# Idle products, a spread q projection and an exchanged order in the last stages of a decoder kernel

## The chip, the cores and the metric

The kernel runs as one program on one core of a Trainium2 chip. The metric is the device time of one execution in microseconds (us). The core has five engines with queues of their own: PE (TensorE, matrix products), DVE (VectorE), ACT (ScalarE), POOL (GpSimd) and SP (SyncE, DMA). They wait for each other through semaphores. TensorE's clock is granted at one of two levels, 2.4 GHz (1.00 in the profile) and 1.2 GHz (0.50).

## The reference

Two decoder layers over 16 batches of 128 tokens with 128 features, all in float32, each part followed by a layer norm over the sum with its input:

```python
x = _layernorm(x + _L0_attn_ref(x, ...))        # causal attention, 16 heads of 64
x = _layernorm(x + _L0_xattn_ref(ctx_1024, x))  # alignment by dynamic time warping
x = _layernorm(x + _L0_ffn_ref(x, ...))         # 8 experts, top 2, capacity 512
x = _layernorm(x + _L1_attn_ref(x, ...))        # plain attention, 32 heads of 32
x = _layernorm(x + _L1_xattn_ref(x, ctx_1024, ctx_1024, ...))  # rope attention, 16 heads of 8
x = _layernorm(x + _L1_ffn_ref(x, ...))         # gated recurrence over the batches
```

The last two parts are:

```python
# _L1_xattn_ref
q = rope(query @ Wq.T + bq); k = rope(key @ Wk.T + bk); v = value @ Wv.T + bv
attn = softmax(einsum('bqhd,bkhd->bhqk', q * 8 ** -0.5, k))
return einsum('bhqk,bkhd->bqhd', attn, v).reshape(B, Sq, 128) @ Wo.T + bo
# _L1_ffn_ref: a scan over the 16 batches
def step(c, xt):
    ft = sigmoid(xt @ wf.T + c @ uf.T + bf); it = sigmoid(xt @ wi.T + c @ ui.T + bi)
    gt = tanh(xt @ wc.T + c @ uc.T + bc)
    return ft * c + it * gt, None
h = tanh(einsum('tbi,oi->tbo', x, wo) + c_final @ uo.T + bo)
```

## The kernel before

The program runs its parts as stages one behind the other, with a barrier of all engines between them: setup, causal attention, alignment, experts, plain attention, and the stage called rope, which holds the second layer's cross attention, its layer norm, the gated recurrence and the last layer norm. The causal and plain stages come from one function, `attention_stage`. At its end PE runs eight products of the identity with 512 columns of constants into a score bank, L328 and L329; nobody reads them.

In `rope_stage` every engine walks the same loop, batches b and in each four slots g, one slot for four heads; t = 4b + g numbers the slots. A batch's work is spread over several turns of the loop. In slots 0 and 2 PE makes the scores of two slots ahead (`scores`, L1464; tile `psc`, four banks): in slot 0 those of slots 2 and 3, in slot 2 those of slots 0 and 1 of the next batch. DVE reduces the maximum of each (`negmax`, L1613), ACT exponentiates with row sums (`prob`, L1540), DVE divides (`share`, L1599, and `prob`, L1602), PE transposes the four heads (`ppt`, L1512), ACT copies them out in slots 0 to 2 (`probT`, L1570) and DVE in slot 3 (L1641), and PE multiplies them with v one slot later (`po`, L1503). `po` gathers a batch over four slots; DVE copies it to `oT` (L1608) in slot 0 of the next batch, between its division of slot 0 and its reduce for slot 2. `ppt` is one bank: the transposes of a slot wait until the last slot's copy is out.

Between these PE runs the items of a list (`items_of`, L1345) that share two banks `pmm` in turn: `xt` (four transposes of x, L1441, for a quad of four batches), `qa` and `qb` (the quad's two q products of 512 columns, L1446), `y` (the output product, L1449, read by DVE at L1620), `rt` (the transpose of the batch's normalised x, L1452) and `ra`, `rb` (the three gates, L1458 and L1460). An item waits until the item two places ahead in the list has been moved out of its bank. `xt`, `qa` and `qb` all stand in one batch, two before the quad's first; ACT moves `xt`, DVE turns `qa` and `qb` into `qr` (L1632) and adds them to `qT` (L1646). DVE updates the recurrent state `c` (L1653 to L1658), POOL makes `kT` (L1709), `v` (L1715), the residual (L1721) and the first layer norm's scaling (L1724 to L1731). The loop starts at batch -2 with the first quad.

Behind the loop stands the last part: `outputs(c)` (L1474) begins the output of a chunk of four batches in a score bank, one product of one row (L1477) and four products with `wo` (L1483), for chunks 0 to 2 in the three slots of batch 16 and for chunk 3 behind the loop. When the last state is there, 16 products with `uo` (L1523) finish the four chunks; ACT takes the tanh, DVE (chunks 0 and 2) and POOL (1 and 3) add x, and DVE computes the statistics and the factors of the last layer norm, first for chunks 0 and 1, then for 2 and 3.

Of the kernel before, what the change touches and what calls it, by code (L numbers as in the profile page):

```python
# [14 lines left out]
P = 128  # L15
NB = 16
# [72 lines left out]
def attention_stage(nc, kind, x_all, xin_all, consts, weights, meanwhile=None):  # L89
# [39 lines left out]
    with ExitStack() as ctx:  # L129
# [89 lines left out]
        with nc.Block() as block:  # L219
# [6 lines left out]
            def _(pe):  # L226
# [101 lines left out]
                for _ in range(8):  # L328
                    pe.matmul(psc[0][:, :], consts["ident"], consts["f32"][:, 0:SPAN], start=True, stop=True)  # L329
# [1010 lines left out]
def rope_stage(nc, x_all, consts, weights, recurrent, out):  # L1340
    G, dh = 4, 8
    LAST = NB + 3
    WIDE = 4 * 136

    def items_of(b):  # L1345
        quad = (b + 2) // 4 if (b + 2) % 4 == 0 and 0 <= b + 2 < NB else None
        early, late = [[] for _ in range(4)], [[] for _ in range(4)]
        if quad is not None:
            early[0].append(("xt", quad))
        if 0 <= b - 1 < NB:  # L1350
            late[1].append(("y", b - 1))
        if quad is not None:
            late[1].append(("qa", quad))
        if 0 <= b - 2 < NB:
            early[2].append(("rt", b - 2))
            late[2].append(("ra", b - 2))
        if quad is not None:
            early[3].append(("qb", quad))
        if 0 <= b - 2 < NB:
            late[3].append(("rb", b - 2))  # L1360
# [3 lines left out]
    for b in range(-2, LAST):  # L1364
# [5 lines left out]
    with ExitStack() as ctx:  # L1370
# [51 lines left out]
        with nc.Block() as block:  # L1422
# [8 lines left out]
            def _(pe):  # L1431
# [53 lines left out]

                for b in range(-2, LAST):
                    early, late = items_of(b)
                    for g in range(G):
                        t = b * G + g
# [3 lines left out]
                        for k, i in early[g]:  # L1493
                            item(k, i)
                        bv, gv = b - (g == 0), (g - 1) % G
# [32 lines left out]
            def _(act):  # L1528
                act.preload_act_table(ACT.Exp)

                for b in range(-2, LAST):
                    quad = (b + 2) // 4 if (b + 2) % 4 == 0 and 0 <= b + 2 < NB else None
                    for g in range(G):
# [15 lines left out]
                        if g == 0 and quad is not None:  # L1549
# [40 lines left out]
            def _(dve):  # L1590
# [3 lines left out]
                for b in range(-2, LAST):  # L1594
# [482 lines left out]
```

## Time and profile before

| | us |
|---|---|
| three runs, median (lowest to highest) | 1222.55 (1219.38 to 1223.46) |
| profiled execution, its own time | 1224.45 |
| its span in the profile | 1222.3 |
| PE busy in the span | 974.4 (80%) |
| DVE busy | 740.0 (61%) |
| ACT busy | 701.2 (57%) |
| POOL busy | 353.4 (29%) |
| mean granted clock of TensorE | 0.902 |

The causal stage ends near 293 us, the alignment fills the stretch to about 450, experts that to about 665, the plain stage ends near 1006, and rope fills the rest. A busy share is an average over stages with different limits. An instruction's time includes its tail, which lies beside the next one; the chain of waits gives the part that counts. The clock is a mean over the stretch that a row covers.

### The profile page before, as it was taken

Reading aid. Unit: us, or ns where it says so; the run is one execution under the profiler, and the core shown is the slowest. Engines: PE = TensorE matmul, PEld = TensorE weight load, DVE = VectorE, ACT = ScalarE, POOL = GpSimd, SP = SyncE. Lnnn points to the kernel's source line nnn. Section 1 sums busy time; section 2 is a strip of 40 time slices with the busy share of each in tenths; the row PEclk is TensorE's granted clock in tenths of the full one; section 3 lists DMA queues with packets and bytes.
Section 4 is the critical chain, followed back from the end, with each engine's and each line's share of the span. In section 5 each row is a group of like instructions: output and inputs, shape, how many; then the busy total and the mean of one; then the engine's idle time right before and its main releaser. Section 6 shows DMA issues by size and latency. Waiting matters only on the chain. (4 is left out here: it accounts for less than half of the span.)

```text
span 1222.3 us, 25580 instructions
## 1 busy us (share of the span) xinstructions
PE 974.4 (80%) x7974; PEld 723.8 (59%) x7974; DVE 740.0 (61%) x1858; ACT 701.2 (57%) x2722; POOL 353.4 (29%) x789
## 2 busy tenths in 40 slices
PE   3999999998400045999995999999999977888885
PEld 2777777776200044777774777777777743445454
DVE  3554555453786677334344577777777744688873
ACT  3766766674500031111112899999999945788873
POOL 2123333321000019000000044544444451455451
PEclk9999999999755556999997899999999995899997
DMA  5500000000431210000000000000000000000000
GB/s 198 138 2 1 0 0 0 0 1 1 82 71 21 69 57 13 1 1 1 0 0 0 2 2 2 0 0 0 0 0 0 2 1 1 1 2 2 1 1 35
DMA packets 23843, 21.58 MB, mean 18 GB/s; under 512 B 5056, under 2 KB 21600, under 8 KB 23104
## 3 DMA queue, kind: packets, MB, share of 16 engines
q1 hardware_dynamic: 17728, 16.82, 5.2%
q10 hardware_dynamic: 6048, 3.95, 1.7%
q8 instruction: 33, 0.54, 0.2%
q14 instruction: 34, 0.28, 0.1%
HBM read 16.54 MB, written 4.22 MB: 17 GB/s over the span
## 5 line engine op out<-in xcount | busy, mean ns | idle before, releaser
L375 ACT ACTIVATE plain_prob<-plain_psc,plain_negmax 128x128 f32<-128x128 f32 x512 | 183.4, 397 | 0.0
L375 ACT ACTIVATION_READ_ACCUMULATOR plain_prob<-plain_psc,plain_negmax 128x1 f32 x512 | 122.1, 238 | 0.0
L1177 ACT ACTIVATE moe_act<-moe_a 128x512 f32<-128x512 f32 x48 | 28.7, 597 | 148.0 <-PE moe_g L1118 148.0
L413 DVE TENSOR_REDUCE plain_negmax<-plain_psc 128x4 f32<-128x512 f32 x128 | 87.7, 686 | 13.5 <-PE plain_psc L245 13.2
L1540 ACT ACTIVATE rope_prob<-rope_psc,rope_negmax 128x128 f32<-128x128 f32 x256 | 90.5, 378 | 9.0 <-DVE rope_negmax L1613 7.4
L405 DVE TENSOR_TENSOR plain_prob<-plain_prob,plain_share 128x512 f32<-128x512 f32 x128 | 91.1, 712 | 4.4
L375 ACT ACTIVATE causal_prob<-causal_psc,causal_negmax 128x128 f32<-128x128 f32 x256 | 91.1, 386 | 1.6 <-DVE causal_negmax L413 1.6
L387 ACT ACTIVATE plain_probT<-plain_ppt 128x512 f32<-128x512 f32 x128 | 78.6, 614 | 18.7 <-PE plain_ppt L321 18.5
L321 PE MATMUL plain_ppt<-const_f_sb,plain_prob 128*128 128x128 f32 x512 | 84.3, 287 | 0.2
L387 ACT ACTIVATE causal_probT<-causal_ppt 128x512 f32<-128x512 f32 x64 | 38.9, 607 | 64.5 <-PE causal_ppt L321 64.5
L267 PE MATMUL plain_pmm<-plain_xT,w_L_attn_w_qkv 128*128 128x128 f32 x512 | 73.4, 289 | 1.5 <-ACT plain_xT L339 1.5
L245 PE MATMUL plain_psc<-plain_kT,plain_qT 32*128 32x128 f32 x1024 | 74.5, 284 | 0.0
L413 DVE TENSOR_REDUCE causal_negmax<-causal_psc 128x4 f32<-128x512 f32 x64 | 43.9, 687 | 48.9 <-PE causal_psc L245 48.9
L267 PE MATMUL causal_pmm<-causal_xT,w_L_attn_w_qkv 128*128 128x128 f32 x512 | 69.0, 285 | 0.5 <-DVE causal_xT L348 0.5
L321 PEld LDWEIGHTS plain_ppt<-const_f_sb,plain_prob 128*128 128x128 f32 x512 | 53.9, 141 | 26.0 <-issue 19.8
L245 PEld LDWEIGHTS plain_psc<-plain_kT,plain_qT 32*128 32x128 f32 x1024 | 62.3, 187 | 10.7 <-issue 10.6
L267 PEld LDWEIGHTS plain_pmm<-plain_xT,w_L_attn_w_qkv 128*128 128x128 f32 x512 | 65.1, 199 | 5.9 <-ACT plain_xT L339 1.1
L1205 DVE SCALAR_TENSOR_TENSOR moe_z<-moe_down,moe_gate,moe_z 128x128 f32 (+1 forms) x112 | 32.2, 345 | 58.1 <-PE moe_down L1135 58.1
L267 PEld LDWEIGHTS causal_pmm<-causal_xT,w_L_attn_w_qkv 128*128 128x128 f32 x512 | 64.4, 198 | 4.3 <-DVE causal_xT L348 0.8
L1135 PE MATMUL moe_down<-proj_last,moe_h 64*128 64x128 f32 x256 | 62.1, 322 | 0.0
L1133 PE MATMUL moe_down<-proj_first,moe_h 128*128 128x128 f32 x256 | 61.0, 320 | 0.0
L944 ACT ACTIVATE dtw_away<-dtw_away 128x512 f32<-128x512 f32 x4 | 2.5, 630 | 100.1 <-DVE dtw_away L969 100.1
(360 smaller groups left out, 2477.5 us busy)
## 6 DMA issues: line engine op xcount, KB each, us to landing
w_L_ffn_c_fc<-in_L_ffn_c_fc_dram SPq DMA_DIRECT2D x1, 1536.0 KB, 10.9
w_L_attn_w_qkv<-in_L_attn_w_qkv_dram SPq DMA_DIRECT2D x1, 1536.0 KB, 6.5
x_all<-in_x_dram SPq DMA_DIRECT2D x4, 256.0 KB, 7.0
w_L_attn_w_qkv<-in_L_attn_w_qkv_dram SPq DMA_DIRECT2D x1, 1024.0 KB, 9.6
ctx_all<-in_ctx_dram SPq DMA_DIRECT2D x1, 1024.0 KB, 5.1
ctxT_all<-in_ctx_T_dram SPq DMA_DIRECT2D x1, 1024.0 KB, 7.0
dist_dram<-dtw_a SPq DMA_DIRECT2D x8, 128.0 KB, 2.5
out_dram<-x_all SPq DMA_DIRECT2D x4, 256.0 KB, 2.0
```

The source lines that it names most:

```text
L245: mm = pe.matmul(s[:, n * P:(n + 1) * P], qT[p][r:r + dh, c * P:(c + 1) * P], kT[p][r:r + dh, c * P:(c + 1) * P], start=not causal, stop=T ...
L267: mm = pe.matmul(m[:, n * P:(n + 1) * P], weights["wqkv"][:, first + n * P:first + (n + 1) * P], xT[p][:, :], start=True, stop=True)
L321: mm = pe.transpose(ppt[:, n * P:(n + 1) * P], prob[g % 2][:, n * P:(n + 1) * P], consts["ident"])
L375: ins = act.activation(prob[ge % 2][:, n * P:(n + 1) * P], psc[ge % 4][:, n * P:(n + 1) * P], ACT.Exp, bias=negmax[:, ge % 4, n:n + 1], ac ...
L387: act.activation(probT[g % 2][:, :], ppt[:, :], ACT.Copy)\
L405: dve.tensor_tensor(pr, pr, spread(share[:, g % 4, :], [P, 4, P]), op=ALU.mult)\
L413: dve.tensor_reduce(negmax[:, gm % 4, :], psc[gm % 4][:, :].rearrange("p (h k) -> p h k", h=4), AX.X, ALU.max, negate=True).then_inc(max_r ...
L1133: pe.matmul(down[e][:, cols], h[p][e][:, cols], first, start=True, stop=False)
L1135: mm = pe.matmul(down[e][:, cols], h[p][2][64 * e:64 * e + 64, cols], last, start=False, stop=True)
L1177: act.activation(act_a[u][:, :], up[u][0][:, :], ACT.Silu)\
L1205: dve.scalar_tensor_tensor(zb, down[e][:, m * D:(m + 1) * D], gate2[:, bass.ds(b * N_EXP + 2 * before + e, 1)], base, ALU.mult, ALU.add).t ...
L1540: ins = act.activation(prob[ge % 2][:, n * P:(n + 1) * P], psc[ge][:, n * P:(n + 1) * P], ACT.Exp, bias=negmax[:, ge, n:n + 1], accum_out= ...
```

## The change

- The idle products at an attention stage's end become 4 after the causal stage and 11 after the plain one.
- Rope's loop starts at batch -4. A quad's `xt` stands in slot 1 of the batch four before the quad (b % 4 == 0), ahead of that slot's other work; `qa` in slot 3 of the same batch; `qb` in slot 3 of the next one. DVE's two turns of q come in slot 0 of the next two batches, its addition in slot 0 of the third as before.
- PE runs one idle product ahead of the first `qa` and three at the start of batch -2.
- In every slot the transposes to `ppt` stand ahead of the product with v.
- `outputs(0)` and `outputs(1)` come behind the slots of batch 16, `outputs(2)` behind the loop, `outputs(3)` between the second and the third chunk's products with `uo`.
- DVE's last part runs in the order sums(0), stats(0), sums(2), stats(1), combine(0), stats(2), refine(0), stats(3), combine(1), refine(1), with the same instructions.

```diff
-                for _ in range(8):
+                for _ in range({"causal": 4, "plain": 11}[kind]):
                     pe.matmul(psc[0][:, :], consts["ident"], consts["f32"][:, 0:SPAN], start=True, stop=True)
...
-    LAST = NB + 3
+    FIRST_BODY, LAST = -4, NB + 3
...
-        quad = (b + 2) // 4 if (b + 2) % 4 == 0 and 0 <= b + 2 < NB else None
+        quad = (b + 4) // 4 if b % 4 == 0 and b + 4 < NB else None
+        late_quad = (b + 3) // 4 if b % 4 == 1 and b + 3 < NB else None
         early, late = [[] for _ in range(4)], [[] for _ in range(4)]
         if quad is not None:
-            early[0].append(("xt", quad))
+            early[1].append(("xt", quad))
         if 0 <= b - 1 < NB:
             late[1].append(("y", b - 1))
-        if quad is not None:
-            late[1].append(("qa", quad))
         if 0 <= b - 2 < NB:
             early[2].append(("rt", b - 2))
             late[2].append(("ra", b - 2))
+            late[3].append(("rb", b - 2))
         if quad is not None:
-            early[3].append(("qb", quad))
-        if 0 <= b - 2 < NB:
-            late[3].append(("rb", b - 2))
+            late[3].append(("qa", quad))
+        if late_quad is not None:
+            late[3].append(("qb", late_quad))
...
+                def keep_busy(times):
+                    for _ in range(times):
+                        pe.matmul(psc[0][:, :], consts["ident"], consts["f32"][:, 0:SPAN], start=True, stop=True)
+
+                for b in range(FIRST_BODY, LAST):
                     early, late = items_of(b)
+                    if b == -2:
+                        keep_busy(3)
                     for g in range(G):
+                        if b == -4 and g == 3:
+                            keep_busy(1)
...
                         for k, i in early[g]:
                             item(k, i)
+                        if 0 <= b < NB:
+                            pe.wait_ge(norm_ready, t + 1)
+                            wait(pe, probT_ready, t)
+                            for n in range(4):
+                                mm = pe.transpose(ppt[:, n * P:(n + 1) * P], prob[g % 2][:, n * P:(n + 1) * P],
+                                                  consts["ident"])
+                            mm.then_inc(prob_turned, 1)
                         bv, gv = b - (g == 0), (g - 1) % G
...
                             mm.then_inc(pv_made, 1)
-                        if 0 <= b < NB:
-                            pe.wait_ge(norm_ready, t + 1)
-                            wait(pe, probT_ready, t)
-                            for n in range(4):
-                                mm = pe.transpose(ppt[:, n * P:(n + 1) * P], prob[g % 2][:, n * P:(n + 1) * P],
-                                                  consts["ident"])
-                            mm.then_inc(prob_turned, 1)
                         for k, i in late[g]:
                             item(k, i)
-                        if b == NB and g < 3:
-                            outputs(g)
-                outputs(3)
+                    if b == NB:
+                        outputs(0)
+                        outputs(1)
+                outputs(2)
                 pe.wait_ge(c_ready, NB + 1)
                 for c in range(4):
+                    if c == 2:
+                        outputs(3)
...
-                        if quad is not None and g in (2, 3):
-                            k, n = (("qa", 0), ("qb", 1))[g - 2]
+                        if g == 0 and b % 4 in (1, 2) and b - b % 4 + 4 < NB:
+                            n, quad = b % 4 - 1, b // 4 + 1
+                            k = ("qa", "qb")[n]
...
+                sums(0)
+                stats(0)
+                sums(2)
+                stats(1)
+                combine(0)
+                stats(2)
+                refine(0)
+                stats(3)
+                combine(1)
+                refine(1)
```

`combine(h)` is the part of the old loop from the aggregates to the variance, `refine(h)` the part from the rough root to the shift.

## Rows read from the trace of the kernel before

**Rows 1.** Windows of 30 us in rope: stretch, busy us (instructions), clock, DMA.
```profile
1020.00:1050.00 30.00, 26.29 (x137) 12.62 (x135) 16.09 (x35) 18.80 (x86) 5.51 (x13) 0.50 0.00 1
1080.00:1110.00 30.00, 25.51 (x212) 14.74 (x210) 25.18 (x61) 24.16 (x112) 13.44 (x32) 1.00 0.01 2
```

**Rows 2.** Chain of waits in rope: start, us, what.
```profile
1028.96 2.01 PE rope_psc L1471 x4
...
1041.54 2.01 PE rope_psc L1471 x4
...
1057.46 1.06 PE rope_psc L1471 x4
...
1076.39 1.06 PE rope_psc L1471 x4
...
1085.95 1.06 PE rope_psc L1471 x4
...
1091.33 0.86 PE rope_pmm L1446 x2
...
1098.80 1.06 PE rope_psc L1471 x4
```

**Rows 3.** Timeline of an ordinary batch: start, us, instruction, idle time before it.
```profile
1077.87 0.29 DVE L1608 COPY rope_oT<-rope_po 128x128 f32<-128x128 f32 x1 [0.39 <-PE rope_po L1503]
...
1078.88 0.69 DVE L1602 TENSOR_TENSOR rope_prob<-rope_prob,rope_share 128x512 f32<-128x512 f32 x1
...
1079.17 0.43 PE L1503 MATMUL rope_po<-rope_probT,rope_v 128*32 128x128 f32 x8 [0.78 <-ACT rope_probT L1570]
...
1079.63 0.66 PE L1512 MATMUL rope_ppt<-const_f_sb,rope_prob 128*128 128x128 f32 x4
...
1080.93 1.13 PE L1471 MATMUL rope_psc<-rope_kT,rope_qT 32*128 32x512 f32 x4 [0.42 <-issue]
```

**Rows 4.** Timeline at the ends of the causal and the plain stage.
```profile
285.56 7.03 PE L329 MATMUL causal_psc<-const_f_sb 128*128 128x512 f32 x16
...
289.54 0.40 POOL L463 TENSOR_TENSOR x_all<-causal_zt,causal_rs 128x128 f32<-128x128 f32 x1
...
293.50 1.28 ACT L635 ACT_TABLE_LOAD   x1 [11.40 <-PEq L36]
...
996.43 7.03 PE L329 MATMUL plain_psc<-const_f_sb 128*128 128x512 f32 x16
```

**Rows 5.** Timeline of rope's first instructions and first softmax.
```profile
1007.58 1.12 POOL L1702 MEMSET rope_v<- 128x544 f32 x2 [1.29 <-POOLq L36]
...
1014.96 1.14 PE L1471 MATMUL rope_psc<-rope_kT,rope_qT 32*128 32x512 f32 x8 [1.65 <-DVE rope_qT L1646]
...
1019.34 1.11 PE L1512 MATMUL rope_ppt<-const_f_sb,rope_prob 128*128 128x128 f32 x4 [3.24 <-DVE rope_prob L1602]
```

**Rows 6.** Timeline of a batch that also makes a quad of q.
```profile
1086.94 0.66 PE L1441 MATMUL rope_pmm<-const_f_sb,x_all 128*128 128x128 f32 x4
...
1088.81 1.04 POOL L1709 TENSOR_TENSOR rope_kT<-kT_all,const_f_sb 128x512 f32<-128x512 f32 x1
...
1089.03 1.37 DVE L1602 TENSOR_TENSOR rope_prob<-rope_prob,rope_share 128x512 f32<-128x512 f32 x1
...
1090.45 0.66 PE L1512 MATMUL rope_ppt<-const_f_sb,rope_prob 128*128 128x128 f32 x4 [0.71 <-DVE rope_prob L1602]
```

**Rows 7.** Windows of 2 us in the plain stage's end and in rope.
```profile
990.00:992.00 2.00, 1.29 (x20) 0.69 (x20) 0.35 (x1) 0.60 (x1) 0.00 (x0) 1.00 0.04 8
992.00:994.00 2.00, 1.09 (x12) 0.95 (x5) 1.07 (x3) 0.00 (x0) 0.40 (x2) 0.70 0.00 0
994.00:996.00 2.00, 2.00 (x12) 2.00 (x11) 0.00 (x0) 0.00 (x0) 1.57 (x6) 0.50 0.00 0
996.00:998.00 2.00, 2.00 (x8) 1.20 (x8) 0.77 (x3) 0.00 (x0) 0.90 (x4) 0.95 0.00 0
1170.00:1172.00 2.00, 1.19 (x17) 0.71 (x14) 1.85 (x5) 1.47 (x7) 1.73 (x4) 1.00 0.00 0
```

**Rows 8.** Timeline of the last part: the first product of outputs(2).
```profile
1195.85 2.07 PE L1477 MATMUL rope_psc<-rows,const_f_sb 1*128 1x512 f32 x2
```

More of the change, by code:

```diff
@@ L1356, in items_of @@
             late[2].append(("ra", b - 2))
+            late[3].append(("rb", b - 2))
         if quad is not None:
-            early[3].append(("qb", quad))
-        if 0 <= b - 2 < NB:
-            late[3].append(("rb", b - 2))
+            late[3].append(("qa", quad))
+        if late_quad is not None:
+            late[3].append(("qb", late_quad))
         return early, late
     order = []
-    for b in range(-2, LAST):
+    for b in range(FIRST_BODY, LAST):
         early, late = items_of(b)
@@ L1484, in outputs @@
                                   recurrent["wo"], start=False, stop=False, skip_group_check=True)
-                for b in range(-2, LAST):
+                def keep_busy(times):
+                    for _ in range(times):
+                        pe.matmul(psc[0][:, :], consts["ident"], consts["f32"][:, 0:SPAN], start=True, stop=True)
+                for b in range(FIRST_BODY, LAST):
                     early, late = items_of(b)
+                    if b == -2:
+                        keep_busy(3)
                     for g in range(G):
+                        if b == -4 and g == 3:
+                            keep_busy(1)
                         t = b * G + g
@@ L1529, in _ @@
                 act.preload_act_table(ACT.Exp)
-                for b in range(-2, LAST):
-                    quad = (b + 2) // 4 if (b + 2) % 4 == 0 and 0 <= b + 2 < NB else None
+                for b in range(FIRST_BODY, LAST):
+                    quad = (b + 4) // 4 if b % 4 == 0 and b + 4 < NB else None
                     for g in range(G):
@@ L1548, in _ @@
                                            bias=recurrent["bias"][2]).then_inc(moved["rb"], 1)
-                        if g == 0 and quad is not None:
+                        if g == 1 and quad is not None:
                             act.wait_ge(made["xt"], quad + 1)
@@ L1592, in _ @@
                    .then_inc(c_ready, 1)
-                for b in range(-2, LAST):
+                for b in range(FIRST_BODY, LAST):
                     for g in range(G):
@@ L1614, in _ @@
                                               AX.X, ALU.max, negate=True).then_inc(max_ready, 1)
-                        quad = (b + 2) // 4 if (b + 2) % 4 == 0 and 0 <= b + 2 < NB else None
                         if g == 2 and 0 <= b - 1 < NB:
@@ L1674, in stats, with combine, refine @@
                         dve.bn_stats(last_st[:, b, :], last_z[:, b * D:(b + 1) * D]).then_inc(last_stats, 1)
-                for h in range(2):
-                    bs = slice(8 * h, 8 * h + 8)
-                    sums(2 * h)
-                    stats(2 * h)
-                    stats(2 * h + 1)
+                def combine(h):
                     for b in range(8 * h, 8 * h + 8):
-                        dve.wait_ge(last_stats, 8 * h + b % 8 + 1)
+                        dve.wait_ge(last_stats, b + 1)
                         dve.bn_aggr(last_mv[:, b, :], last_st[:, b, :]).then_inc(last_aggr, 1)
                     dve.wait_ge(last_aggr, 8 * h + 8)
+                    bs = slice(8 * h, 8 * h + 8)
                     link(dve.tensor_scalar(var[:, bs], last_mv[:, bs, 1], 1e-5, None, ALU.add))
+                def refine(h):
+                    bs = slice(8 * h, 8 * h + 8)
                     dve.wait_ge(rough_ready, h + 1)
```

## The prediction, made before the changed kernel had run

> **What bounds the kernel now.** Read the 30 us windows first. TensorE (PE) is busy for most of every stage, but its granted clock differs between its two levels, 2.4 GHz (1.00) and 1.2 GHz (0.50): in the last stage (rope) it is 0.50 from 1020 to 1050 us and 1.00 from 1080 to 1110 at about the same busy time [rows 1]. The chain of waits, read at the score products (L1471) of heads' groups 2 and 3, which open a batch, gives the price: at 0.50 they come at 1028.96 and 1041.54, a batch of 12.6 us; at 1.00 at 1076.39, 1085.95 and 1098.80: 9.56 us for an ordinary batch, 12.85 us for one that also makes a quad of q [rows 2]. So the stretch at 0.50 costs some 3 us a batch and a quad 3.3 us.
>
> The timeline of an ordinary batch at 1.00 shows what turns the loop. Call the start of that score product by the chain (1076.39) zero. PE makes them until 1.06, then the product with v of the last slot (`po`, L1503). DVE sits idle 0.39 us for it, copies `oT` at 1.48, then reduces the next maximum and normalises slot 1 at 2.49; only after that can PE transpose slot 1, at 3.24. PE fills the time with the transposes of slot 0 (L1512, right behind `po`) and slot 0's product with v (2.78), so that its longest idle piece there is 0.78 us [rows 2, 3]. DVE works nearly without a break from `oT` on; `po` is a link of the loop, slot 0's transposes are not.
>
> **The change part by part.** *Idle products.* A 512-column one takes 0.88 us (7.03 for 8; 16 records) [rows 4]. After the causal stage there are 4 less: PE ends near 289.1 instead of 292.6, and POOL's last write (289.94) ends the stage, as it does ahead of rope, where POOL's own first work at 1007.58 follows 1.29 us of idle time [rows 4, 5]. By that the next stage starts at 291.2 instead of 293.50, a gain of up to 2.3. Price from the other side: PE then idles 2.1 us instead of 0.95, and if the clock falls there the next stage starts slow, 3.4 us at the lower level, 1.7 lost, perhaps twice. I take -1 (bounds -2.3, +1). The 3 more after the plain stage end at 996.43+7.03+2.6=1006.1, under POOL's end (1007.58-1.29=1006.29): no cost; without that cover it would be 2.6.
>
> *Prologue of rope.* PE waited 1.65 us for `qT` ahead of the first scores at 1014.96 [rows 5], behind two q products at the lower clock that began near 1009.5. At the higher clock one takes 0.86 [rows 2]; `qT` is then ready near 1012.9, but the 3 idle products hold PE until 1009.5+1.7+2.6=1013.9. Scores start there: -1.1 (bounds -2, 0). Behind them PE still waits 3.2 us for the first softmax [rows 5], so I expect the clock to fall there even so.
>
> *Cold first batches.* With transposes ahead of `po`, ACT copies `ppt` while PE runs `po` (0.66 us at the lower clock); PE then leaves no gap. The clock comes back in this trace after PE ran full-width products without a gap (from 993 on, back at 996.2) [rows 7]. q's products now sit in batch 0 and 1, so I let it rise near the end of batch 0, not at 1050.8. From the first scores to batch 3's the run of before took 42.5 us (1014.96 to 1057.46). After: the filling batch, 14.0 before (1014.96 to 1028.96), 14.5 now that it holds a q product; two batches at 9.9, less 1.3 for the six recurrent products (0.22 each) that batch 1 has not, plus 1.4 for the rest of the quad, plus 3.4 for one fall of the clock (below): 37.8. So -5 (bounds -10, 0) [rows 2, 5].
>
> *q over three batches.* A quad cost 3.3 us. The four transposes now fall into the gap of slot 1: nothing. The two q products (0.86 each on the chain [rows 2]) stand between the last slot and the next scores, where PE is late: 1.7. DVE's three operations (0.7 each) move into slot 0 behind the reduce, ahead of slot 1's share: 0.0 to 0.6 each, taken 0.5 in all. 2.2 instead of 3.3, and rather more than two quads of them: -1.6 (bounds -6, +1).
>
> *Transposes ahead of `po`, in every slot.* In slot 0 it pushes `po` back by the 0.59 us of four transposes (0.66 with the tail), and with it `oT`, the reduce and slot 1's normalise: from 2.49 to 3.08. The quad batch of before is the same experiment: there four transposes of x stand ahead of `po`; normalise starts 3.08 after the scores (1085.95), 0.22 us after POOL's `kT` product, and takes 1.37 us instead of 0.69; slot 1's transposes come at 4.50 [rows 3, 6]. So they come at 3.83 or, if `kT` blocks, at 4.50. Slot 0's `po` follows them now (0.59, then 0.4), then y (a quarter of q's columns, 0.22), then the next scores: 5.0 or 5.7, against 4.54 [rows 3]. The reduce that reads these started 0.4 us after them: that slack takes up most of the first. In slot 3 transposes come up to 0.3 us earlier, but PE is itself late there and gives nothing back. So an ordinary batch costs +0.1 to +0.75; taken 0.4, over the 12 batches from 3 to 14: +4.8. The Trainium skill (SBUF — State Buffer, "Who interferes with whom") says that a DVE instruction with two SBUF inputs and a GpSimd one that reads SBUF exclude each other, and that the first to start keeps the ports. The 1.37 us agrees; by that rule the upper end, +9, holds as long as `kT` starts first.
>
> *What that does to the clock.* Between slot 3's `po` (ends 2.0) and slot 1's transposes PE now has nothing: 1.8 us, or 2.5 if blocked, where before 0.98 us of work lay in the same time. Where did the clock fall at such density? At 992.8 (0.70 as the mean of 2 us), after 1.29 us busy of 2 (transposes and `po` as here) and a pause; it held at 1170 to 1172 with 1.19, which has fuller stretches on both sides [rows 7]. The new slots 0 and 1 are thinner than that place: 1.0 us of work in the 3.5 us after the scores. I expect the clock to fall there in most batches and to return in the dense second half. The shortest low stretch lasted from 992.8 to 996.2, 3.4 us, the longest in this stage over 30 [rows 1, 7]; in a batch whose second half is dense I take 6.8. PE's work takes nearly twice as long in it (1.11 against 0.66 us for four transposes with their tail [rows 3, 5]) and lies on the loop's path behind slot 1, so 3.4 us are lost each time. The batches 4, 8 and 12 have x's transposes in the gap; of the other nine I let seven fall: +23.8 (bounds 0, +41 for all twelve).
>
> *The end.* Before, outputs(2) (2.07 us for its first product, some 2.0 for the others, at the lower clock [rows 8]) stood ahead of batch 14's last gate, and y(15) behind outputs(0). Both go: the last gates come some 5.5 us earlier. Back come outputs(2) ahead of the last 16 products (+0.9 beyond the wait for c) and outputs(3) in their midst, 2.2 us, for which the sum of chunk 2, now ahead of the statistics of chunk 1, waits on DVE. DVE's interleaving saves about 1 us. Net -3 (bounds -6, +1).
>
> Sum: -1 -1.1 -5 -1.6 +4.8 +23.8 -3 = +16.9. Against the profiled execution's 1224.45 us (span 1222.3) that is 1241.4; its runs have a median 1.9 lower, so 1239.
>
> **The rivals.** (a) *The clock holds in the loop* (chance 0.33). For it: none of the 12 batches after 1057 lost it, and I judge a gap that no row shows. Against: the fall at 992.8. Then +23.8 is missing: 1215.6; with the order at +0.1 and the end at -6, 1209. Range 1204 to 1218. This is the other side; it decides as soon as fewer than two batches lose the clock. The Trainium skill (TensorE: Matmul & The Clock Gate, "Why this matters for your kernels") warns only of idle gaps between bursts longer than these; by that rule the time is this rival's. (b) *The parts cancel* (0.10): two or three falls (+7 to +10) or `kT` blocking in every batch (+9) against the gains: 1219 to 1226. (c) *Every batch falls* (0.12): 41 instead of 23.8, +17: 1256, with 14 us batches: up to 1262. For it: the gap stands in each of them. (d) The idle products do nothing at all for rope's scores, since the clock falls in the first softmax anyway: that costs my sum the 1.1 of the prologue only, and lies inside the cases above.
>
> **How the numbers follow.** My forecast, falls in some half to three quarters of the batches (0.45, own range 1227 to 1250), gives 1239. With (a) at 0.33, (b) 0.10, (c) 0.12 the range that leaves out 2 in 10 is 1207 to 1257. No change means within 0.3% (3.7 us), what a measurement of this kernel can tell. Faster 0.35, same 0.09, slower 0.56.
>
> **What would show it.** The granted clock from 1050 to 1180: well under 1.00 if I am right, 1.00 if (a) is. Slot 1's transposes 3.8 to 4.5 us after the scores' start, with a PE wait for DVE's normalise of 1.8 to 2.5 us. Normalise means near 1.37 in slot 1 if `kT` blocks. Quad batches within 2.5 us of ordinary ones. The alignment stage's first ACT load 2.3 us earlier. Scores of batch 0 about 1 us earlier relative to rope's start. I am wrong if PE's longer gap leaves the clock alone, or if DVE gets to slot 1 without waiting for `po`.

## The result and the profile after

The changed kernel takes 1261.95 us (median of 4 runs, 1260.22 to 1266.05), the kernel before 1220.97 (4 runs): ratio 1.0356, 95% interval 1.0313 to 1.0399. It is slower, as forecast, but by 41 us and not by 17, and it lies above the range. The profiled execution took 1260.91 us, 36.5 more than the 1224.45 of before. Here and below, the ratios leave out slow runs, those more than 1.5% above the fastest of their kernel (two of e1's five, and one of 1287.46 us of the kernel before), and the medians count them.

The chain of waits places these 36.5 us. First the q products (L1447) and the score products (L1472) in it: start, us, what.

```profile
1008.19 1.11 PE rope_psc L1472 x8
...
1021.58 2.01 PE rope_pmm L1447 x2
1023.58 2.00 PE rope_psc L1472 x4
...
1037.95 2.01 PE rope_pmm L1447 x2
1039.96 2.01 PE rope_psc L1472 x4
...
1056.56 1.06 PE rope_psc L1472 x4
...
1070.12 1.06 PE rope_psc L1472 x4
...
1080.20 0.86 PE rope_pmm L1447 x2
1081.06 1.06 PE rope_psc L1472 x4
...
1095.60 1.06 PE rope_psc L1472 x4
...
1201.24 1.06 PE rope_psc L1472 x4
...
1214.26 1.06 PE rope_psc L1472 x4
```

1008.19 is the first score product, 1023.58, 1039.96 and 1056.56 open batches 1, 2 and 3, 1214.26 opens batch 15. From the first scores to batch 3's the run took 48.4 us where before it took 42.5 [rows 2, 5]; from there to batch 15's, twelve batches, which I call the loop, 157.7 us (13.1 each) against 120.7 (10.06 each, quads included); from batch 15's scores to the end 44.5 against 44.1. Ahead of rope and in its prologue it is the other way:

```profile
284.71 3.60 PE L329 MATMUL causal_psc<-const_f_sb 128*128 128x512 f32 x8
...
288.68 0.40 POOL L463 TENSOR_TENSOR x_all<-causal_zt,causal_rs 128x128 f32<-128x128 f32 x1
...
290.23 1.28 ACT L635 ACT_TABLE_LOAD   x1 [8.97 <-PEq L36]
...
1001.69 1.12 POOL L1725 MEMSET rope_v<- 128x544 f32 x2 [1.29 <-POOLq L36]
```

Rope starts 5.9 us earlier (1001.69 against 1007.58 [rows 5]), and its first scores stand 6.43 us behind its start instead of 7.38. Sum: -5.9 -1.0 +6.0 +37.0 +0.4 = +36.5.

The granted clock says what sort of time this is. Windows of 30 us of the same trace: stretch, TensorE (PE) busy us (instructions), clock.

```profile
1020.00:1050.00 30.00, 24.56 (x108) 0.50 0.00 1
1050.00:1080.00 30.00, 26.34 (x185) 0.79 0.00 1
1080.00:1110.00 30.00, 25.04 (x152) 0.77 0.00 1
1110.00:1140.00 30.00, 23.70 (x175) 0.85 0.01 2
1140.00:1170.00 30.00, 25.10 (x148) 0.73 0.00 1
1170.00:1200.00 30.00, 26.35 (x171) 0.74 0.00 1
```

Before, the clock was 1.00 in all of the loop; the window from batch 3's scores to batch 15's, in the trace of the kernel before:

```profile
1057.40:1178.10 120.70, 101.78 (x869) 1.00 0.01 2
```

The clock has two levels, so a mean of 0.77 over 30 us is 13.8 us at 0.50. PE's busy time barely differs from the 25.51 us of 1080 to 1110 before: busy time shows nothing of the loss. The loop holds ten low stretches of 3.4 to 10.2 us, 68.3 us at 0.50 together. Here is one of them, in batch 5, in windows of 2 us.

```profile
1086.00:1088.00 2.00, 2.00 (x14) 0.68 0.00 0
1088.00:1090.00 2.00, 2.00 (x9) 0.50 0.00 0
1090.00:1092.00 2.00, 2.00 (x15) 0.50 0.00 0
1092.00:1094.00 2.00, 2.00 (x17) 0.61 0.00 0
1094.00:1096.00 2.00, 2.00 (x12) 1.00 0.00 0
```

The clock is low while PE is wholly busy: the row with the low clock is the dense second half of the batch, and the cause stands ahead of it. The timeline of slots 0 and 1 of batch 14 shows it: start, us, instruction, idle time before it.

```profile
1201.17 1.13 PE L1472 MATMUL rope_psc<-rope_kT,rope_qT 32*128 32x512 f32 x4
...
1202.23 0.66 PE L1508 MATMUL rope_ppt<-const_f_sb,rope_prob 128*128 128x128 f32 x4
...
1202.71 1.04 POOL L1732 TENSOR_TENSOR rope_kT<-kT_all,const_f_sb 128x512 f32<-128x512 f32 x1
...
1202.82 0.43 PE L1519 MATMUL rope_po<-rope_probT,rope_v 128*32 128x128 f32 x8
...
1203.31 0.29 DVE L1620 COPY rope_oT<-rope_po 128x128 f32<-128x128 f32 x1 [1.52 <-PE rope_po L1519]
...
1204.32 0.69 DVE L1614 TENSOR_TENSOR rope_prob<-rope_prob,rope_share 128x512 f32<-128x512 f32 x1
...
1205.06 0.66 PE L1508 MATMUL rope_ppt<-const_f_sb,rope_prob 128*128 128x128 f32 x4 [1.82 <-DVE rope_prob L1614]
```

`po` follows slot 0's transposes, DVE waits 1.52 us for it (0.39 before [rows 3]), and PE then has nothing for 1.82 us. Slot 1's transposes come 3.9 us after the scores.

So it is in batches 12 to 14. In the other seven batches with a fall (3, 5, 6, 7, 9, 10, 11) a turn or the addition of q, which the change puts in DVE's slot 0, stands ahead of slot 1's normalise as well. The gap is then 2.42 to 2.58 us, and the transposes come 4.5 to 4.65 us after the scores. Timeline of batch 5, ahead of the stretch shown above:

```profile
1083.93 0.74 DVE L1644 SCALAR_TENSOR_TENSOR rope_qr<-rope_pmm,columns,const_f_sb 128x512 f32<-128x512 f32 x1
...
1084.79 0.69 DVE L1614 TENSOR_TENSOR rope_prob<-rope_prob,rope_share 128x512 f32<-128x512 f32 x1
...
1085.54 0.66 PE L1508 MATMUL rope_ppt<-const_f_sb,rope_prob 128*128 128x128 f32 x4 [2.48 <-DVE rope_prob L1614]
```

The first batches are lost in the same way. The first softmax leaves PE idle for 3.24 us as before; the clock falls in this wait, at 1011.6, and stays at 0.50 for 44 us (34 before). Timeline of PE in batches 0 and 1:

```profile
1012.50 1.12 PE L1508 MATMUL rope_ppt<-const_f_sb,rope_prob 128*128 128x128 f32 x4 [3.24 <-DVE rope_prob L1614]
...
1029.70 1.12 PE L1508 MATMUL rope_ppt<-const_f_sb,rope_prob 128*128 128x128 f32 x4 [2.48 <-DVE rope_prob L1614]
```

The other two batches at 0.50, 1 and 2, have 2.48 us of nothing ahead of slot 1's transposes each.

### The profile page after: what moved, and what is told of

It reads as the page before. It is cut to its first block and busy times, and to the rows that moved or that the text cites. A ratio compares the mean times of both kernels' runs of the same rounds, so it can differ in the third digit from the quotient of the medians.

```text
span 1258.8 us, 25561 instructions
## 1 busy us (share of the span) xinstructions
PE 1005.8 (80%) x7949; PEld 740.2 (59%) x7980; DVE 731.1 (58%) x1858; ACT 704.6 (56%) x2722; POOL 347.2 (28%) x789
## 5 line engine op out<-in xcount | busy, mean ns | idle before, releaser
L1508 PE MATMUL rope_ppt<-const_f_sb,rope_prob 128*128 128x128 f32 x256 | 55.0, 354 | 36.6 <-DVE rope_prob L1614 36.4
L1508 PEld LDWEIGHTS rope_ppt<-const_f_sb,rope_prob 128*128 128x128 f32 x256 | 39.5, 182 | 59.4 <-DVE rope_prob L1614 49.3
```

## The experiments

Each experiment has its own ratio to the kernel before, whose median in the four groups of runs was 1217.6, 1217.7, 1216.6 and 1222.1 us. The stretches are read from each kernel's one trace like those above (score products and granted clock). A trace shows one execution, which need not be like the median: it is the fastest of its kernel's runs in e1 (1211.58 us), e5 (1237.29), e6 (1209.81) and e10 (1204.94), and the slowest in e2 (1262.75) and e9 (1237.10).

| kernel | median us | ratio (95%) | to batch 3 | loop | us at 0.50 in loop |
|---|---|---|---|---|---|
| before (its own profile) | 1220.97 | 1 | 42.4 | 120.7 | 0 |
| changed | 1261.95 | 1.0356 (1.0313-1.0399) | 48.4 | 157.7 | 68.3 |
| e1 order back | 1229.51 | 1.0113 (1.0047-1.0179) | 41.4 | 125.2 | 13.7 |
| e2 order alone | 1259.23 | 1.0331 (1.0262-1.0399) | 48.5 | 163.0 | 81.9 |
| e3 changed, two idle products a batch | 1229.46 | 1.0100 (1.0033-1.0167) | 37.3 | 136.3 | 6.8 |
| e4 slot 0's order alone | 1240.20 | 1.0191 (1.0130-1.0252) | 42.9 | 136.5 | 30.7 |
| e5 changed, slot 0 back | 1244.02 | 1.0243 (1.0202-1.0284) | 44.3 | 137.5 | 37.5 |
| e6 spread of q alone | 1219.06 | 1.0030 (0.9999-1.0062) | 34.4 | 123.9 | 13.7 |
| e7 end alone | 1227.96 | 1.0106 (1.0029-1.0184) | 42.5 | 125.0 | 13.7 |
| e8 before, cold start filled | 1216.08 | 0.9981 (0.9956-1.0006) | 39.4 | 126.9 | 17.1 |
| e9 changed, one idle product a batch | 1234.20 | 1.0152 (1.0113-1.0192) | 39.2 | 141.5 | 23.9 |
| e10 e8 and a small one a batch | 1213.72 | 0.9962 (0.9926-0.9998) | 37.7 | 120.8 | 0 |
| e11 e1, the clock held | 1211.48 | 0.9979 (0.9944-1.0014) | 33.7 | 119.9 | 0 |
| e12 idle counts alone | 1221.98 | 1.0038 (0.9997-1.0078) | 45.0 | 123.7 | 13.7 |
| e13 changed, cold start filled | 1263.72 | 1.0365 (1.0318-1.0412) | 45.5 | 167.1 | 92.2 |
| e14 spread of q, the clock held | 1208.85 | 0.9905 (0.9872-0.9939) | 35.4 | 119.9 | 0 |

**e1: the order back.** The block "wait for normalise, four transposes" goes behind the product with v again, in all slots of the changed kernel.

```diff
-                        if 0 <= b < NB:
-                            pe.wait_ge(norm_ready, t + 1)
...
-                            mm.then_inc(prob_turned, 1)
                         bv, gv = b - (g == 0), (g - 1) % G
                         if 0 <= bv < NB:
...
                             mm.then_inc(pv_made, 1)
+                        if 0 <= b < NB:
+                            pe.wait_ge(norm_ready, t + 1)
...
+                            mm.then_inc(prob_turned, 1)
```

> The changed kernel with the product with v (po) ahead of the slot's transposes (ppt) again, in all four slots; q over three batches, the idle products and the new end stay. Theory (the order costs the time, through the granted clock: it opens a stretch without work ahead of slot 1's transposes, and TensorE drops to 0.50 there in most batches): an ordinary batch goes back to about 9.6 us at a granted clock of 1.00 over most of 1050 to 1170 us, and the time falls to 1205 to 1222 us, 40 us or more under the changed kernel. Rival one (the spread of q, which puts no full batch of recurrent and q work together, or the end costs most): 1240 us or more, with batches of 12 to 13 us still. Rival two (only a part of the 37 us lost in the loop is the order's): 1222 to 1240, with some falls left.

1229.51 us: some 30 of the 41 us come back, less than my theory's 40, which is rival two. The five runs spread from 1211.58 us at a mean clock of 0.913 to 1232.80 at 0.891. The trace, with two falls of the clock in the loop, is that of the fastest; what the others lost, and where, no trace shows.

**e2: the order alone.** The diff of e1 read backwards, on the kernel before.

> The kernel before with only the order changed: the slot's transposes ahead of the product with v, in all four slots. Theory (the order alone makes the loss through the clock): 1250 to 1265 us, the twelve batches from batch 3 on take 145 us or more instead of 120.7, and the granted clock in 1060 to 1180 us lies near 0.8 instead of 1.00. Rival (the order needs the spread of q beside it, since a quad's products made one dense batch in four): 1222 to 1240 us. Rival two (the order costs nothing by itself): 1219 to 1224.

1259.23 us: the order alone makes the loss. Eleven of its twelve batches have a fall, and the gap ahead of slot 1's transposes is 1.82 us in nine of the twelve. Windows of its loop, PE only:

```profile
1060.00:1090.00 30.00, 25.96 (x165) 0.75 0.01 1
1090.00:1120.00 30.00, 24.73 (x163) 0.78 0.00 1
```

It also lengthens the first three batches, from 42.4 to 48.5 us, by itself.

**e3: the gap filled.** In the changed kernel, behind slot 0's product with v:

```diff
+    if g == 0 and 0 <= b < NB:
+        for _ in range(2):
+            pe.matmul(psc[0][:, :], consts["ident"], consts["f32"][:, 0:SPAN], start=True, stop=True)
```

> The changed kernel, nothing left out, with two idle products of 512 columns added in slot 0 of every batch, behind its product with v: they write a bank of PSUM that the next scores overwrite, and fill the stretch in which TensorE waits for slot 1's normalise (1.82 us in batch 14). If the clock is the cause (theory), more work on TensorE makes the kernel quicker: granted clock near 1.00 from 1060 to 1220 us, batches of about 10.2 us instead of 13.1 (9.6 and up to 0.6 for the order and the filling), 30 us saved: 1225 to 1235 us. Rival (the order's cost is on the path through DVE and the product with v, not the clock): the two products add 0.43 us each at the higher and 0.85 at the lower clock to a batch that has no room, and the time is 1262 us or more, up to 1280.

More work on the engine that seemed the bound makes the kernel 32 us quicker: 1229.46 us. After one fall in batch 3 the clock is 1.00 from 1064.4 us to the last product; the rows are windows of 30 us and the gap of batch 14:

```profile
1070.00:1100.00 30.00, 28.86 (x212) 1.00 0.01 2
1100.00:1130.00 30.00, 28.02 (x205) 1.00 0.01 2
```

```profile
1178.48 1.98 PE L1526 MATMUL rope_psc<-const_f_sb 128*128 128x512 f32 x4
...
1180.78 0.66 PE L1508 MATMUL rope_ppt<-const_f_sb,rope_prob 128*128 128x128 f32 x4 [0.31 <-DVE rope_prob L1617]
```

This settles clock against path. My price in the expectation was wrong: an idle product takes 0.88 us, not 0.43 (each is two records). Two leave 0.31 us of the gap, PE is busy for 28.9 and 28.0 us of 30, and behind batch 3 the batches take 10.5 to 11.6 us.

**e4: slot 0's order alone**, in the kernel before; the block stands twice, each under a condition.

```diff
+                        if g in (0,):
+                            if 0 <= b < NB:
...
                         bv, gv = b - (g == 0), (g - 1) % G
...
+                        if g not in (0,):
+                            if 0 <= b < NB:
```

> The kernel before with the order changed in slot 0 alone (one of four). Theory (the gap ahead of slot 1's transposes is what matters, and slot 0's transposes were its filling): most of the loss of all four slots, 1240 to 1260 us, with a PE wait of 1.5 us or more ahead of slot 1's transposes. Rival (the loss is spread over the slots, each giving a quarter): about 1230 us. Rival two (the other three slots carry it): 1221 to 1226.

1240.20 us, at the lower edge of what the theory allowed: slot 0 makes 23 of the 42 us. The wait of 1.5 us or more that I expected ahead of slot 1's transposes isn't there: it is 0.78 to 1.38 us in the loop, and the clock fell six times all the same. Where its clock is 1.00 a plain batch takes 9.50 us (1079.18 to 1088.68): exchanged alone, slot 0 costs the path nothing.

**e5: slot 0 back in the changed kernel**, slots 1 to 3 exchanged.

```diff
+                        if g in (1, 2, 3):
+                            if 0 <= b < NB:
...
                         bv, gv = b - (g == 0), (g - 1) % G
...
+                        if g not in (1, 2, 3):
+                            if 0 <= b < NB:
```

> The changed kernel with slot 0's product with v ahead of its transposes again; slots 1 to 3 keep the new order. From the runs so far: slot 0 alone took 1240 us (loop 136.5 us for twelve batches) against 120.7 in the kernel before, all four slots 163. Theory (each exchanged slot thins the same stretch between slot 0 and slot 1's transposes or delays what feeds it, and slot 0 carries about half of the loss): 1238 to 1248 us. Rival (slot 0 is what opens the gap, the others are harmless without it): about 1229 us, the time of the changed kernel with the whole order back. Rival two (slots 1 to 3 carry the loss by themselves): 1255 us or more.

1244.02 us, as the theory said, which rules out slot 0 as the sole cause. At 1.00 its plain batches take 9.49 us too.

**e6: the spread of q alone**, in the kernel before with the change's conditions on ACT and DVE.

```diff
-        quad = (b + 2) // 4 if (b + 2) % 4 == 0 and 0 <= b + 2 < NB else None
+        quad = (b + 4) // 4 if b % 4 == 0 and b + 4 < NB else None
+        late_quad = (b + 3) // 4 if b % 4 == 1 and b + 3 < NB else None
...
+            early[1].append(("xt", quad))
...
+            late[3].append(("qa", quad))
+        if late_quad is not None:
+            late[3].append(("qb", late_quad))
```

> The kernel before with only q spread over three batches (transposes in slot 1 of the batch 4 ahead, the two products in slot 3 of it and of the next). With the order back the changed kernel still took 1229.5 us against 1217.6, with two short falls of the clock in its loop. Theory (the spread takes a dense block out of some batches and leaves others nearer the edge, so that the clock falls now and then): 1224 to 1232 us. Rival (the spread is neutral or gains what was predicted, 1.6 us, and the rest comes of the idle products or the end): 1214 to 1220.

1.0030 (0.9999 to 1.0062): no difference, the rival. Its trace, that of the fastest of ten runs, splits in two: 34.4 us to batch 3 instead of 42.4, then 13.7 us at 0.50 in the loop. The 34.4 don't repeat: e1, which has the same loop behind the new idle products, took 41.4.

**e8: the cold start filled**, in the kernel before; e10 adds the last two lines.

```diff
+    if (b, g) == (-1, 3):
+        for _ in range(3):
+            pe.matmul(psc[3][:, :], consts["ident"], consts["f32"][:, 0:SPAN], start=True, stop=True)
+    for _ in range({(0, 1): 1, (0, 3): 2, (1, 1): 1, (1, 3): 1}.get((b, g), 0)):
+        pe.matmul(psc[g - g % 2][:, :], consts["ident"], consts["f32"][:, 0:SPAN], start=True, stop=True)
+    if g == 0 and 0 <= b < NB:
+        pe.matmul(psc[g - g % 2][:, 0:256], consts["ident"], consts["f32"][:, 0:256], start=True, stop=True)
```

> The kernel before, nothing left out, with eight idle products of 512 columns added at the start of rope only: three while TensorE waits for the first softmax, one and two in batch 0 (ends of slots 1 and 3), one and one in batch 1. They stand where the recurrent products of later batches will stand. Theory (the first three batches are long because the clock is at 0.50 there, and it comes back once TensorE's gaps are closed): the clock returns before 1040 us instead of at 1050, batch 3's scores come 4 to 8 us earlier after the first scores than the 42.4 of before, and the time is 1210 to 1214 us, under both kernels. Rival (the clock stays at 0.50 until about 1050 whatever TensorE does, and the idle products only lengthen batches that are full): 48 us or more, and 1223 us or more.

Batch 3 comes 39.4 us after the first scores. (The text of e10's expectation says 32.8: there I had taken the score products of batch 3's other half, which the added products part from the first; 39.4 is the like-for-like figure.) That is 3 us less than before, not the 4 to 8 that I expected. The clock is back at 1014.7 instead of 1050.8, but the loop loses it three times: 0.9981 (0.9956 to 1.0006), neither theory's time.

**e9: one idle product** where e3 has two.

> The changed kernel with one idle product of 512 columns behind slot 0's product with v in every batch, not two. With two the clock was 1.00 from 1070 to 1210 us and the time 1229.5, but TensorE was busy for 94% and more, and a batch took 10.5 to 11.6 us. Theory (two products are more than the gap; one, 0.88 us, keeps the clock and leaves the batch to DVE): batches of 10.2 to 10.8 us, 1218 to 1228 us. Rival (one product is too little and the clock falls in a part of the batches): 1235 us or more.

1234.20 us with four falls in the loop, between the theory and the rival and nearer to the rival.

**e7: the end alone** (with DVE's interleaved order of the change) **and e12: the idle counts alone**, each in the kernel before.

```diff
-                        if b == NB and g < 3:
-                            outputs(g)
-                outputs(3)
+                    if b == NB:
+                        outputs(0)
+                        outputs(1)
+                outputs(2)
...
+                    if c == 2:
+                        outputs(3)
```

```diff
-                for _ in range(8):
+                for _ in range({"causal": 4, "plain": 11}[kind]):
...
+                    if b == -1:
+                        keep_busy(3)
...
+                        if b == -2 and g == 1:
+                            keep_busy(1)
```

> The kernel before with only the new end: the output products of chunks 0 to 3 placed as in the changed kernel, and DVE's statistics interleaved. Theory of the prediction (the last gates come earlier, 3 us gained): about 1214.5 us, 41 us from batch 15's scores to the end. Rival, which I now hold likelier (what the end takes is set by the clock that it meets: 44.2 us with a stretch at 0.50 near 1190 in the kernel before, 39.9 us at 1.00 with the same end in the kernel with q alone spread): within 2 us of the kernel before, either sign.

> The kernel before with only the counts of idle products changed: 4 behind the causal stage, 11 behind the plain one, one and three between q's products and the first scores of rope. Theory (they do next to nothing, as rope's start lay between 1000 and 1008 us with either count in the runs so far): 1214 to 1220 us, the first scores 6.4 us behind the start of rope instead of 7.4. Rival (the shorter pause ahead of the alignment stage gains what rope's earlier start of 5.9 us in the profile of the changed kernel suggests): 1210 to 1213 us.

Neither gains. e7's 1227.96 us is outside what either theory allowed; its profile has two falls in a loop whose code is that of the kernel before, and 46.3 us at the end, with 13.7 us of them at 0.50. The first fall, at 1075.9, comes in a batch whose longest idle piece of PE is the 0.78 us of [rows 3]; an instruction, then windows of PE:

```profile
1073.51 0.43 PE L1503 MATMUL rope_po<-rope_probT,rope_v 128*32 128x128 f32 x8 [0.78 <-ACT rope_probT L1573]
...
1074.00:1076.00 2.00, 1.58 (x10) 0.97 0.01 4
1076.00:1078.00 2.00, 2.00 (x13) 0.50 0.00 0
```

Why it falls there and held in the one trace of the kernel before isn't settled. The single runs of the kernel before spread too, from 1207.80 us at a mean clock of 0.915 to 1224.28 at 0.899, so one and the same kernel has more or less time at 0.50 from run to run. e12's 1221.98 us lies above both of its ranges; it has its first scores 6.44 us behind rope's start as forecast, and three falls in its loop.

**e10 and e11: the clock held**, with the 256-column product. e10 is the whole diff shown at e8; e11 is e1 with the same lines, where the table of products is the one below.

```diff
+    for _ in range({(0, 1): 1, (0, 3): 1, (1, 1): 1}.get((b, g), 0)):
```

> The kernel before with the eight idle products of the cold start (as in the run before) and, in each batch, one idle product of 256 columns behind slot 0's transposes, in the 0.78 us for which TensorE waits there for ACT's copy. In the run with the cold start alone the first three batches shrank from 42.4 to 32.8 us, but the loop then lost the clock three times (17.1 us at 0.50) and gave 7.8 us back. Theory (the loop of the kernel before stands near the edge, and 0.44 us more work a batch keeps the clock at no cost on its path): loop 116 to 122 us with the clock at 1.00, 1205 to 1211 us. Rival (a small filler does not change whether the clock falls, or it lies on the path): loop 128 us or more, 1216 us or more.

> The changed kernel with the product with v ahead of the transposes again, with idle products at the cold start (three in the first softmax, one each at the ends of slots 1 and 3 of batch 0 and of slot 1 of batch 1) and the small one of 256 columns in each batch: all parts of the change but the order, with the clock held. Theory (all that the other parts lack is the clock): first three batches 33 us, loop 117 to 122 us, 1203 to 1211 us. Rival (the spread of q costs by itself, with the clock at 1.00): loop 124 us or more at 1.00, 1214 us or more.

Both traced loops run at 1.00 throughout (120.8 and 119.9 us). With the clock level, the trace gives the bare price of the spread of q: in e11 the batches 4 to 7 take 10.60, 10.96, 9.39 and 9.79 us, 40.7 for a quad's turn, against 12.85, 9.38, 9.56 and 9.55, 41.3, with q in one batch. The whole loop, with two such turns and a batch 3 of 9.80 instead of 9.38 us, is 0.8 us shorter. The times, 1213.72 and 1211.48 us, lie above the theories' ranges, e10's between theory and rival. Its trace is of the fastest of ten runs, at a mean clock of 0.928 where the other nine have 0.917 to 0.921; whether these lost more in the loop or outside it isn't shown.

**e13: the changed kernel with its start filled; e14: the spread of q with the clock held**, without the new counts and the new end. Both have the start's lines as in e11; e13 is the changed kernel and lacks the small product, e14 is e6 and has it.

> The changed kernel as it stands, with its new order in all slots, and six idle products of 512 columns at the start of rope only (three in the first softmax, one each at the ends of slots 1 and 3 of batch 0 and of slot 1 of batch 1). Theory (the first three batches are long in the changed kernel because the clock stays at 0.50 in them): 48.4 us shrink to 34 to 40, the loop behind them stays at 150 us or more since its gap is not filled, and the time is 1248 to 1256 us. Rival (the new order itself lengthens these batches, or the clock falls in them in spite of the products): 44 us or more, 1260 us or more.

> The kernel before with q spread over three batches, six idle products at the start of rope and the small one of 256 columns in each batch: the changed kernel's spread held at 1.00, with the old order, the old counts of idle products ahead of rope and the old end. Theory (the counts and the new end are worth 1 us at most either way): within 2 us of the run that had both, 1209 to 1213 us, about 0.995 of the kernel before. Rival (they cost, as the runs with either alone suggest, 1222 and 1228 us against 1217): 1203 to 1207 us. Rival two (they gain): 1214 us or more.

In e13 the rival holds. Windows of PE:

```profile
1010.00:1020.00 10.00, 8.62 (x59) 1.00 0.00 0
1020.00:1030.00 10.00, 7.52 (x40) 0.88 0.01 2
1030.00:1040.00 10.00, 9.53 (x44) 0.50 0.00 0
1040.00:1050.00 10.00, 7.52 (x40) 0.50 0.00 1
```

The clock is up through the first softmax and batch 0. It falls at 1027.6 in batch 1, for 24 us, behind the first gap of 2.48 us (1023.4 to 1025.9) and while that batch's one idle product runs. The new order loses the clock wherever it is found, not only at a cold start. Its trace also has one plain batch at 1.00 throughout, batch 13, by the chain:

```profile
1195.32 1.06 PE rope_psc L1472 x4
...
1200.57 1.06 PE rope_psc L1472 x4
...
1205.39 1.06 PE rope_psc L1472 x4
```

10.07 us (1195.32 to 1205.39): the price of the order in all four slots with the clock level is 0.5 us a batch over the 9.55 of before. The batches 12 and 14 of e9, with their idle product in the gap, take 10.1 us too.

e14 has the lowest time of all: 1208.85 us, 0.9905 (0.9872 to 0.9939) of the kernel before. That is a gain of 1%, and the interval lies wholly under 1. Its loop, in a trace of 1211.03 us:

```profile
1080.00:1110.00 30.00, 27.22 (x227) 1.00 0.00 1
1110.00:1140.00 30.00, 26.29 (x219) 1.00 0.01 2
```

It has neither the new counts nor the new end. Its median is 0.15 us under the theory's range, its ratio is under that of e11, which has both (0.9979): by the ratios the two parts cost up to some 0.7%, as the runs with either alone suggest, but the two were timed in different groups, so that I hold only that they gain nothing.

## Why the prediction was wrong

The mechanism was right: the order thins the stretch ahead of slot 1's transposes, and the clock falls there. The sum failed in these terms.

**Cold first batches: -5 predicted, +6.0 measured.** The failed sentence is "PE then leaves no gap". I removed the wait for ACT's copy and forgot that at 0.50 too PE waits for DVE's normalise, for which `po` is now late: 1.82 us in the batches 1 and 2 of e2, and 2.48 in those of the changed kernel, where DVE's turn of q stands ahead of it too. So the clock can't come back as I let it. The order lengthens these batches by itself (e2: +6.1). What the spread of q gives there isn't settled: e6's trace shows 8 us less than before, that of e1 with the same loop 1.0 less. I had applied the order's damage to the loop and not to the batches in which the clock had yet to rise. This is 11 of the 20 us by which the sum missed the profiled execution.

**The clock falls in the loop: +23.8 predicted, about 32 measured.** I let seven of twelve batches fall for 6.8 us each, 47.6 us at 0.50. The stretches have the length that I took, 6.8 us in the mean, but there are ten, 68.3 us. The price is borne out. A loop with the clock level takes 120.7 us (119.9 with q spread, e11 and e14), and the order adds 0.5 us a batch. The loops of e2, e13 and the changed kernel are longer than that by 36, 41 and 32 us, and were at 0.50 for 81.9, 92.2 and 68.3: 0.44 to 0.47 us lost for each us at 0.50, where I took 0.5. The count was mis-sized: I excused the batches 4, 8 and 12, in which x's transposes stand in the gap, and two of the other nine. By the openings above, the ten stretches lie one in each batch from 3 to 14 but for 4 and 8. Those two held (they take 10.94 and 10.93 us, with a gap of 1.24), but that was in part luck: in e13, whose loop is the same, both fell and batch 13 held. Batch 12 makes no quad, since `b + 4 < NB` fails there, and none of the others was spared. So ten falls of 6.8 us, not seven. The gap, too, was longer than the 1.8 us that I gave it in seven of the ten, by DVE's work for q in slot 0. It isn't needed for the loss: e2, without that work, has eleven falls.

**The order on the path: +4.8 predicted.** About right: 0.5 us a batch in e13, about 6 in all. Slot 0 alone or slots 1 to 3 alone cost nothing (9.50, 9.49 us); it takes both. `kT` did not block normalise: that of slot 1 takes 0.69 us in the rows above and in every batch of that trace. The rule of the Trainium skill (SBUF — State Buffer, "Who interferes with whom") that the first to start keeps the ports agrees with that only in that `kT` (1202.71 to 1203.75) had ended when normalise started at 1204.32. Two other traces bear it out: in batch 14 of e13 normalise started 0.50 us after `kT` and took 1.09 us, `kT` its 1.04; in batches 12 to 14 of e5 `kT` started 0.09 us after normalise and took 1.50 us, normalise its 0.69.

**q over three batches: -1.6 predicted, -0.8 measured.** It is -0.6 for a quad's turn and -0.8 for the loop at a level clock (e11, e14). My sum was loose here: 2.2 instead of 3.3 is -1.1 a quad, which for the two quads of the loop is -2.2.

**The end: -3 predicted, +0.4 measured.** With the clock at 1.00 up to PE's last product the old end takes 39.8 us (e6, e10, e12, e14) and the new one 40.2 (e11); with 10 us at 0.50 ahead of that product both take 44 to 45 (the kernel before and e4; the changed kernel). So the last gates' earlier place bought nothing that the four outputs ahead of the last products did not take back, and the 2.07 us of [rows 8] was a price of the clock, which the rearrangement does not change.

**Idle products and prologue: -1 and -1.1 predicted.** The prologue gave -0.95. The alignment stage's first load came 3.3 us earlier (290.23 against 293.50 [rows 4]), 0.9 of it because the causal stage itself was earlier (288.68 against 289.54), where I took a net 1; but the start of rope lies between 997.4 and 1007.6 us in the eight profiles with the old counts and between 994.8 and 1006.9 in the eight with the new ones, so that the 5.9 us of the one profile are within its scatter, and e12 gained nothing.

Of the rivals, (c) with every batch falling, 1256 to 1262, came nearest, and (a) is refuted. Its reason stood behind a rule of the Trainium skill (TensorE: Matmul & The Clock Gate, "Why this matters for your kernels"): no idle gaps over some 3 us. The measurement decides against it here. In the loop of the changed kernel no gap was longer than 2.58 us and ten batches lost the clock, three of them with 1.82 us as the longest; in e7 it fell with 0.78.

## What to carry to other kernels

When two blocks are exchanged on TensorE, work out how long it is then without work before the next wait ends, in every stage and at either level of the clock, and apply it first where the clock has still to rise. Lost clock does not show as idle time: put the granted clock beside the busy time, and multiply the time at 0.50 by about half. In this kernel a small idle product, in a wait that was there anyway, held the clock of the loop in the three traces that have it. Where the clock falls now and then, gains of 1% are better judged with it held, since a trace shows one execution alone.

## What the runs showed of the hardware

- More work, less time: 1.76 us of idle products a batch took the changed kernel from 1262 to 1229 us (e3), with the clock in the loop from a mean of 0.78 (1050 to 1200) to 1.00 behind batch 3.
- A loop whose code is unchanged can lose the clock in one trace and hold it in another: 0 us at 0.50 in the profile of the kernel before, 13.7 in those of e7 and e12, 17.1 in that of e8, behind other idle products or ahead of another end. Whether the change elsewhere does this or only the execution isn't shown. Raising the clock early (e8) was followed by three falls later.
- 0.44 us of product a batch, in a wait of 0.78 us, went with 0 us at 0.50 in the loops of e10, e11 and e14, where e8, e1 and e6, nearest to them without it, have 17.1, 13.7 and 13.7. It cost nothing there (120.8 us against 120.7).
- The low stretches of the loops last from 3.4 to 10.2 us.
- DVE's product of two tiles and POOL's `kT` lengthen the one that starts second: 0.69 to 1.09 us (e13) and 1.04 to 1.50 us (e5).
